# Second attention of a gated transformer kernel: softmax steps, residual updates and the next group's first queries in another order at each change of group

### Which function is being tuned?

```python
q = _rope((query @ wq).reshape(bs, s, 32, 128).transpose(0, 2, 1, 3))
k = _rope((key @ wk).reshape(bs, s, 8, 128).transpose(0, 2, 1, 3))
v = (value @ wv).reshape(bs, s, 8, 128).transpose(0, 2, 1, 3)
scores = jnp.einsum('bhgqd,bhkd->bhgqk', q.reshape(bs, 8, 4, s, 128), k) / sqrt(128)
w = softmax(where(mask, scores, -1e9), axis=-1)
out = jnp.einsum('bhgqk,bhkd->bhgqd', w, v)
x = x + tanh(g_xattn[1]) * (out in rows of 4096 @ wo)     # query is the layer norm of x
```

### What does the change do?

The order of operations on ScalarE and VectorE is changed for groups 1 to 6; in group 7 only the add of tile 6 moves ahead of less_max(2), and group 0 stays as it was. No operation is added or taken away. TensorE and GpSimd keep their lists.

- ScalarE: the swap of the next group's query tile 0 goes ahead of exp(3).
- VectorE: the add of output tile 6 goes ahead of less_max(2). normalise(2) and the cosine of query tile 0 go ahead of less_max(3). rotate(0) and the cosine of query tile 1 go ahead of normalise(3).

```diff
--- before.py
+++ after.py
@@ -1203,6 +1203,8 @@
                     transposed(0)
                     transposed(1)
                     out_high(0)
+                if late(g) and q:
+                    swap(g + 1, 0)
                 if late(g):
                     exp(g, 3)
                 for i in range(AHEAD):
@@ -1211,7 +1213,7 @@
                     if i == AHEAD - 1 and q:
                         transposed(0)
                         transposed(1)
-                    if q:
+                    if q and (i or not late(g)):
                         swap(g + 1, i)
                 if not late(g):
                     wo_high(g, woh)
@@ -1379,27 +1381,37 @@
                 less_max(1)
                 limit(3)
                 normalise(0)
-                less_max(2)
                 if late(g):
                     add(g - 1, PAIRS - 2)
+                less_max(2)
                 normalise(1)
                 if late(g):
                     add(g - 1, PAIRS - 1)
+                if late(g) and q:
+                    normalise(2)
+                    cosine(g + 1, 0)
                 if not q:
                     out_low(0)
                 if not late(g):
                     cosine(g + 1, 0)
                 less_max(3)
-                normalise(2)
+                if not (late(g) and q):
+                    normalise(2)
                 if not q:
                     out_low(1)
-                for i in range(AHEAD):
-                    if q and (i or late(g)):
-                        cosine(g + 1, i)
-                    if i == 0:
-                        normalise(3)
-                    if q and i < AHEAD - 1:
-                        rotate(g + 1, i)
+                if late(g) and q:
+                    rotate(g + 1, 0)
+                    cosine(g + 1, 1)
+                    normalise(3)
+                    rotate(g + 1, 1)
+                    cosine(g + 1, 2)
+                else:
+                    normalise(3)
+                    for i in range(AHEAD if q else 0):
+                        if i:
+                            cosine(g + 1, i)
+                        if i < AHEAD - 1:
+                            rotate(g + 1, i)
                 for u in range(0, PAIRS if q else 0, 2):
                     two_low(u)
                     for i in range(u + AHEAD, min(u + AHEAD + 2, QT + 1)):
```

### Where does the old version spend its time?

One profiled execution on the slowest core, in us unless ns is written; L12 is line 12 of the kernel. 1 busy time (PEld: TensorE's weight loads), 2 busy tenths in 40 slices (PEclk: granted clock), 3 DMA queues, 4 the chain that ended last, 5 costly groups with the idle time before them and its releaser, 6 DMA issues. The chain is left out here.

```text
span 819.2 us, 16323 instructions
## 1 busy us (share of the span) xinstructions
PE 753.5 (92%) x6160; PEld 572.6 (70%) x6160; DVE 568.2 (69%) x920; ACT 356.8 (44%) x654; POOL 318.2 (39%) x246
## 2 busy tenths in 40 slices
PE   4899999999979998789999899899999999998995
PEld 2687777777755556667777677677687677777682
DVE  4897879888934755864864955955946847848756
ACT  6656675666625213343343343343533523523321
POOL 2754665457522313551533424423423523513110
PEclk8999999999989999899999999999999999999997
DMA  7432211221119100210310310401202101100002
GB/s 296 159 106 78 77 38 39 77 77 51 40 30 244 43 9 20 78 51 1 105 51 1 105 48 7 146 1 43 110 0 99 55 0 51 51 0 27 1 1 103
DMA packets 35410, 51.63 MB, mean 63 GB/s; under 512 B 5675, under 2 KB 17963, under 8 KB 35379
## 3 DMA queue, kind: packets, MB, share of 16 engines
q1 hardware_dynamic: 35235, 50.93, 18.9%
q10 hardware_dynamic: 144, 0.29, 0.1%
HBM read 40.73 MB, written 10.49 MB: 63 GB/s over the span
## 5 line engine op out<-in xcount | busy, mean ns | idle before, releaser
L1258 POOL TENSOR_TENSOR g_qsw<-g_qsw,att_sinq 128x512 f32<-128x512 f32 x64 | 82.3, 1291 | 210.3 <-ACT g_qsw L1165 210.3
L87 PE MATMUL att_a_ps<-att_xTh,att_wql 128*128 128x512 f32 x256 | 105.1, 410 | 14.4 <-DVE g_qcos L1307 10.1
L1165 ACT ACTIVATE g_qsw<-att_a_ps 64x512 f32<-64x512 f32 x128 | 75.9, 593 | 83.1 <-PE att_a_ps L87 65.1
L87 PE MATMUL att_a_ps<-att_xTh,att_wqh 128*128 128x512 f32 x256 | 100.1, 391 | 0.0
L87 PE MATMUL att_a_ps<-att_xTl,att_wqh 128*128 128x512 f32 x256 | 100.0, 391 | 0.0
L87 PE MATMUL att_a_ps<-g_woh,g_ol 128*128 128x512 f32 x224 | 89.7, 400 | 1.8 <-POOL g_wol L1264 1.8
L87 PE MATMUL att_a_ps<-g_woh,g_oh 128*128 128x512 f32 x224 | 89.2, 398 | 0.0
L87 PE MATMUL att_a_ps<-g_wol,g_oh 128*128 128x512 f32 x224 | 89.1, 398 | 0.0
L1307 DVE TENSOR_TENSOR g_qcos<-att_a_ps,att_cosq 128x512 f32<-128x512 f32 x64 | 44.2, 690 | 57.7 <-ACT g_qsw L1165 57.6
L1371 DVE SCALAR_TENSOR_TENSOR all_x_all<-att_a_ps,all_small,all_x_all 128x512 f32<-128x512 f32 x64 | 47.8, 747 | 49.1 <-PE att_a_ps L87 49.1
L1190 ACT ACTIVATE g_oh<-g_o_ps 128x512 fp32r<-128x512 f32 x56 | 30.4, 595 | 102.9 <-PE g_o_ps L1492 102.8
(11 more groups left out here) (187 smaller groups left out, 1635.2 us busy)
## 6 DMA issues: line engine op xcount, KB each, us to landing
att_wq_land<-in_wq SPq DMA_DIRECT2D x8, 1024.0 KB, 5.8
att_wo_land<-in_wo SPq DMA_DIRECT2D x8, 1024.0 KB, 5.2
k_scratch<-a_krot SPq DMA_DIRECT2D x8, 512.0 KB, 2.6
v_scratch<-a_vrow SPq DMA_DIRECT2D x8, 512.0 KB, 3.6
att_kT<-k_scratch SPq DMA_DIRECT2D x8, 512.0 KB, 3.6
att_vr<-v_scratch SPq DMA_DIRECT2D x8, 512.0 KB, 3.4
a_ctx_t<-in_ctx SPq DMA_DIRECT2D x8, 256.0 KB, 3.6
a_land<-in_wk SPq DMA_DIRECT2D x8, 256.0 KB, 3.7
```

The costliest lines, as they stand in the source:

```text
L87: last = pe.matmul(out, w, m, start=(k == 0 and n == 0), stop=(k == k_steps - 1 and n == 2))
L1165: act.activation(qsw[h:h + 64, i % 2], bank("q", i, first)[64 - h:128 - h, :], ACT.Copy)\
L1258: pool.tensor_tensor(t, t, sinq[:].rearrange("p (o q) -> p o q", o=1).broadcast_to([P, D // SEQ, SEQ]), ALU.mult).then_inc(s["qsin"], 1)
```

### How fast was the old version?

| | |
|---|---|
| median of 3 runs | 821.9 us (820.85 to 822.75) |
| the profiled execution | 821.1 us, span of its trace 819.2 us |
| TensorE (PE) busy | 753.5 us, 92% |
| VectorE (DVE) busy | 568.2 us, 69% |
| ScalarE (ACT) busy | 356.8 us, 44% |
| GpSimd (POOL) busy | 318.2 us, 39% |
| cosine, L1307, 128x512 | 64 times, mean 690 ns |
| add, L1371, 128x512 | 64 times, mean 747 ns |
| low part of wo on GpSimd, L1264, 128x512 | 28 times, mean 1503 ns |
| exp of a chunk, L1176, 128x512 | 32 times, mean 632 ns |

### What happened to the run time?

About level: a run takes 0.43% less time than it did.

The changed kernel took 818.21 us (median of 8 runs, 815.65 to 821.99) against 821.77 us for the kernel before in the same comparison: a ratio of 0.9957, with a 95% interval of 0.994 to 0.9974. That is 3.6 us less. The profiled execution took 817.7 us, with a span of 815.9 us.

The account below looks back on a forecast made before the run. The prediction took TensorE to bound the kernel where the change acts. Six group changes at 1.1 us gave 6.6 us less, the last group adding next to nothing; it forecast 815.6 us, range 811.5 to 820.0.

Parts of the forecast that it names:

- six group changes at 1.1 us each: At each of 6 group changes the attention matmuls start about 1.1 us earlier, not 1.8: 6.6 us less in all.
- TensorE's wait ahead of query tile 2 for VectorE's cosine of tile 0: At group changes: cosine about 2 us earlier, at or before the end of the transposes, so the 1.45 us idle goes.
- its wait ahead of tile 0 for the add of output tile 6: Query tile 0 waits for this add, 2.3 us in 6 waits; moving it earlier removes up to 0.4 us each.
- the 1.8 us that the prediction took as the most there was: Ceiling per group change from both removed TensorE waits: about 1.8 us in each of 6 groups, 11 us.
- ScalarE's copies of the transposed probabilities to PT: Before attention: with exp(3) near 528.5, swap 1 and copies end near 531; attention starts 1.1 us earlier, not 1.8.
- the copies alone set what is kept: At group changes: the copies, behind exp(3) and tile 1's swap, limit the attention's earlier start to about 1.1 us.
- the case that the change would fail: less_max(3) slips beyond 529, attention starts 0.5 us later, later query tiles await cosines: 825 us; chance of slower 0.08.
- the earlier add brings up to 0.4 us: At group changes, the add of output tile 6 moved earlier removes up to 0.4 us more of TensorE's waiting.

### Why was the prediction right, and what it sized wrong?

The forecast was 815.6 us, 6.2 us less than before, by way of six group changes at 1.1 us each (which makes 6.6 us; the forecast stood 0.3 us above its own sum). The kernel took 818.2 us, 3.6 us less, and 818.85 us against 821.0, 2.2 us less, when both were run again: the right direction and inside the range, at a third to little over half of the size.

- **That TensorE's wait ahead of query tile 2 for VectorE's cosine of tile 0 (1.45 us in each group) and its wait ahead of tile 0 for the add of output tile 6 (0.4 us) would go: right.** TensorE's waits for cosine fell from 9.2 to 1.2 us, those for the add from 2.3 us to none, and query tile 2 starts 2.6 us earlier counted from the second chunks of scores. That is more than the 1.8 us that the prediction took as the most there was. It is the whole of the change on VectorE and ScalarE that does this: with the swap alone moved, tile 2 still waited 1.1 us, the group shortened by only 0.32 us and the kernel took 820.2 us against 821.0, no difference clear of noise.
- **That ScalarE's copies of the transposed probabilities to PT, behind exp(3) and another swap, would give part of it back: right, with a term too large.** exp(3) comes 2.1 us later than before, and the attention waits 1.7 us for the copies. On the time scale of the trace before, the copies were forecast to end near 531 and ended at 531.18, but TensorE was ready for the attention at 529.60 and not at 530.3 to 530.6, so it stands idle for 1.7 us where the forecast left it about half a microsecond. 1.1 us was put on each group, and the groups went from 58.47 to 57.63 us, 0.84 us, or 5.0 us in six groups instead of 6.6.
- **That the copies alone set what is kept: not so.** With the copies moved ahead of exp(3) the wait for them vanished and the attention began another 1.8 us earlier, yet the groups lasted 57.70 to 57.76 us, no less than 57.63. VectorE finished the cosine of tile 2 at 22.0 us after the scores in both kernels, and output tile 0 started at the same time (25.33 against 25.34 us), now held up by VectorE. VectorE's chain is a second limit at nearly the same place, which the prediction named only for the case that the change would fail.
- **That the earlier add brings up to 0.4 us: wrong.** The prediction priced it by TensorE's wait alone. With the add put back the groups lasted 58.52 us, 0.89 us more, and the kernel took 823.7 us, slower than before the change. The add delays exp(2), and with it the copies of wo and GpSimd's low parts, by just enough (0.66 us) that VectorE's multiplication in normalise(1) begins before GpSimd does: 0.69 us instead of 1.57. Without the earlier add the group is no shorter than before the change. The Trainium skill, in "SBUF — State Buffer", section "SBUF: two separate sides", says that a VectorE operation with two SBUF inputs and a GpSimd operation that reads SBUF lock each other out for a whole instruction, and that the one that starts first goes ahead. The trace agrees in which of them is held up: VectorE's multiplication took 0.69 us when it was first and 1.57 us when GpSimd was.
- **That TensorE's clock stays as it is: an unstated step that failed, and the likely reason why 3.6 and 2.2 us came instead of 5.0.** The old idle was in two pieces, 0.4 and 1.45 us, the new one is a single 1.7 us before the attention. Behind it, in one of six groups in each of the two traces of the changed kernel, the granted clock fell to 0.5 (1.2 GHz) for a little over 3 us, matmuls followed at 0.43 us instead of 0.23, and that group lasted 59.24 us instead of 57.63. The mean granted clock of a whole execution was 0.978 with the change (18 runs) and 0.981 without (36 runs). With 16 surplus transposes put into that wait, no group of the one trace was slowed and the kernel took 815.9 us, 5.9 us less than before. The Trainium skill, in "TensorE: Matmul & The Clock Gate", section "Part 1: The HAM clock gate", says that the clock is gated by how busy TensorE has recently been, and gives 426.7 ns from start to start at the lower level for 512 columns; the 0.43 us here agrees.

The main cause of the measured outcome: each of the six group changes became 0.84 us shorter (58.47 to 57.63 us), since TensorE exchanges 1.85 us and more of waits for query banks against one wait of 1.7 us for PT that starts from an earlier point (the attention begins 18.30 us after the scores instead of 19.13), and in each of the two traces 1.6 us of the 5.0 us is lost to the lower clock behind that wait. The first part is shown by the period in both traces of the changed kernel and by the loss of the 0.84 us when the add alone is put back; the second rests on three traces (these two and the one with the add put back), on the mean clocks and on the faster time, 815.9 us, when the idle is filled.

What stays open: why the stretch at the lower clock follows some of the long waits and not others. From 348 to 745 us, most of group 0 and groups 1 to 6, the eight traces had five, each beginning within 1.6 us of the end of an idle of 1.66 to 1.79 us; 21 of the 26 idles of that length had none, and no shorter idle there had one. But in group 7, near 756 us, three of the eight traces (one of the changed kernel, one of the kernel before, and the one with the swap alone moved) had such a stretch behind an idle of 0.98 or 0.99 us that came soon after one or two shorter ones. So the length of a single idle does not decide it. And in group 0 both traces of the kernel before have one where the six of the others have none; it may be chance.

### What carries over to other kernels?

When a reordering removes a wait of the bounding engine, follow each engine that was moved to the next thing it delivers to that engine: what was delayed (here exp(3) and the copies behind it) sets the new wait, and the gain is at most the difference of the two start times there, not the wait that left. Then look at the wait behind that one too: with the copies moved ahead the attention came 1.8 us earlier and nothing of it was left at the end of the group. An operation off the critical path can be worth more by what it delays than by what it delivers; price each by whether it lets VectorE's two-input steps on SBUF run before GpSimd begins. And if TensorE has to stand idle, read the granted clock behind the idle: filling it with useless transposes gained 2.3 to 3.0 us here (815.9 against 818.2 and 818.85 us).

### What did the runs show of the hardware that was not expected?

- An idle of TensorE of only 1.66 to 1.79 us was followed by a little over 3 us at the lower granted clock (0.5), in 5 of the 26 waits of that length in eight traces; one such stretch costs 1.6 us in a group (59.24 against 57.63 us), and 0.7 us in group 0. In three traces one came behind an idle of 0.98 or 0.99 us.
- Surplus transposes in the idle made the kernel faster, from 818.85 to 815.87 us, with the groups at 57.63 us in both, but for the one of 59.24 us.
- Whether VectorE's two-input multiplication started 0.40 us before GpSimd's first low part or 0.26 us behind it changed its duration from 0.69 to 1.57 us. It started 8.98 us after the scores in both kernels; GpSimd's start moved from 9.38 to 8.72 us.
